# The first expert layer's combine weights: the product on VectorE in place of POOL

**Profiler page.** One profiled execution on the slowest core, in us unless ns is written; L12 is line 12 of the kernel. 1 busy time (PEld: TensorE's weight loads), 2 busy tenths in 40 slices (PEclk: granted clock), 3 DMA queues, 4 the chain that ended last, 5 costly groups with the idle time before them and its releaser, 6 DMA issues.

```text
span 1584.5 us, 29158 instructions
## 1 busy us (share of the span) xinstructions
PE 1495.0 (94%) x9433; PEld 1308.0 (83%) x9433; DVE 1124.1 (71%) x3031; ACT 745.2 (47%) x1967; POOL 505.5 (32%) x355
## 2 busy tenths in 40 slices
PE   7999999999999988999999999989899799998997
PEld 5989888888989876887888888878788688987886
DVE  5878787787878776555558677867977737442697
ACT  5666666665757543343442353325232534454221
POOL 3323222222323101432337424634673412000650
PEclk9999999999999999999999999999999899999999
DMA  7564646463655203665676557646565679798874
GB/s 268 199 218 172 245 172 221 152 236 141 241 182 200 87 1 118 190 195 181 197 217 216 154 181 217 196 160 192 173 210 169 217 271 290 246 298 261 287 260 143
DMA packets 129737, 315.87 MB, mean 199 GB/s; under 512 B 15968, under 2 KB 39216, under 8 KB 128608
## 3 DMA queue, kind: packets, MB, share of 16 engines
q1 hardware_dynamic: 125024, 301.95, 58.5%
q0 software_dynamic: 4608, 12.59, 2.4%
HBM read 225.35 MB, written 88.60 MB: 198 GB/s over the span
## 4 chain that ended last, share of the span: by engine, by line
PE 46%; issue 22%; DVE 13%; POOL 12%; ACT 5%; DMA 2%; SPq 1%; DVEq 0%; ACTq 0%; POOLq 0%
PE psum L511 40%; POOL act_sb L836 6%; POOL mix L854 3%; POOL xs L866 2%; PE psum L1732 2%; DVE s_sb L1314 1%; PE psum L1743 1%; ACT p_sb L968 1%; PE psum L1722 1%; PE psum L1968 1%; ACT kT_hi L927 1%; DVE s_sb L1312 1%; POOL square_sum L858 1%; DVE kT_lo L1196 1%; DVE pT_lo L1329 1%
## 5 line engine op out<-in xcount | busy, mean ns | idle before, releaser
L511 PE MATMUL psum<-xT_hi,gu_w 128*128 128x512 f32 x1088 | 374.7, 404 | 11.7 <-DVE act_sb L1463 11.4
L836 POOL TENSOR_TENSOR act_sb<-act_sb,comb 128x512 f32<-128x512 f32 x96 | 158.6, 1652 | 382.4 <-DVE act_sb L1463 382.4
L511 PEld LDWEIGHTS psum<-xT_hi,gu_w 128*128 128x128 f32 x1088 | 206.8, 190 | 65.2 <-DVE act_sb L1463 13.4
L1009 ACT ACTIVATE gated<-psum 128x512 f32<-128x512 f32 (+1 forms) x138 | 82.5, 598 | 377.8 <-PE psum L511 375.4
L1463 DVE TENSOR_TENSOR act_sb<-psum,gated 128x512 f32<-128x512 f32 (+1 forms) x138 | 94.9, 688 | 176.4 <-PE psum L511 167.5
L511 PE MATMUL psum<-xT_lo,gu_w 128*128 128x512 f32 x544 | 216.6, 398 | 0.0
L790 POOL TENSOR_TENSOR split_stage<-raw_stage,split_stage 128x768 fp32r<-128x768 f32 x56 | 103.1, 1841 | 352.4 <-ACT split_stage L917 352.4
L511 PEld LDWEIGHTS psum<-d_w,act_hi 128*128 128x128 f32 (+1 forms) x1104 | 150.7, 189 | 13.4 <-issue 1.5
L511 PE MATMUL psum<-d_w,act_hi 128*128 128x256 f32 (+1 forms) x1104 | 155.1, 283 | 0.0
L966 ACT ACTIVATE p_sb<-s_sb,neg_max 128x128 f32<-128x128 f32 x128 | 51.6, 403 | 171.8 <-DVE neg_max L1314 171.8
L511 PEld LDWEIGHTS psum<-xT_lo,gu_w 128*128 128x128 f32 x544 | 103.3, 190 | 19.1
(11 more groups left out here) (257 smaller groups left out, 4026.3 us busy)
## 6 DMA issues: line engine op xcount, KB each, us to landing
gu_w<-w_split SPq DMA_DIRECT2D x138, 512.0 KB, 3.9
w_split<-split_stage SPq DMA_DIRECT2D x56, 768.0 KB, 4.0
d_w<-w_split SPq DMA_DIRECT2D x138, 256.0 KB, 4.1
bw<-l_w SPq DMA_DIRECT2D x63, 496.0 KB, 3.7
xs<-zeros SPq DMA_DIRECT2D x21, 1280.0 KB, 7.4
raw_stage<-w_all SPq DMA_DIRECT2D x56, 384.0 KB, 4.5
decay_all<-decay_dram SPq DMA_DIRECT2D x32, 384.0 KB, 5.2
in_w<-w_split SPq DMA_DIRECT2D x40, 256.0 KB, 4.2
```

Source lines behind the costliest of these rows:

```text
L511: last = nc.tensor.matmul(out_ap, w, m, start=start and n == 0, stop=stop and n == len(pairs) - 1, **kw)
L836: pool.tensor_tensor(act_sb[:, s % 2, :], act_sb[:, s % 2, :], comb[:, comb_block(s) % 2, :], ALU.mult).then_inc(comb_done, 1)
L1009: act.activation(gated[to, s % 2, :], psum[0:to.stop - to.start, G_BANK, :], ACT.Silu).then_inc(gated_ready, 1)
```

**Starting point.**

| what | value |
|---|---|
| median of 3 runs | 1584.48 us (1583.87 to 1586.47) |
| the profiled execution | 1586.65 us, its span 1584.5 us |
| mean granted clock of TensorE | 0.989 |
| busy, share of the span | PE 94%, DVE 71%, ACT 47%, POOL 32% |
| chain that ended last | PE psum L511 40%, POOL act_sb L836 6%, POOL mix L854 3% |
| TensorE's waits, 640 to 1195 us | act_sb L1463 7.6 us in 7, x L1217 2.9 us in 1, conv L1512 2.9 us in 2 |
| VectorE's waits for TensorE at L1463, 640 to 1195 us | 137.3 us in 61 |
| DVE act_lo L1469, 640 to 1195 us | 98, mean 855 ns |
| DVE mix L1534 (scan), 640 to 1195 us | 24, mean 2619 ns |

**Reference program.**

```python
def _L0_ffn_ref(hidden_states, gate_w, wg, wu, wd, sg, su, sd):
    x = hidden_states.reshape(-1, HID)                   # HID = 256
    scores = jax.nn.sigmoid(x @ gate_w)                  # 32 experts
    topk_w, topk_i = jax.lax.top_k(scores, TOP_K)        # TOP_K = 6
    topk_w = topk_w / (jnp.sum(topk_w, axis=-1, keepdims=True) + 1e-20)
    combine = jnp.sum(jax.nn.one_hot(topk_i, N_EXP, dtype=topk_w.dtype) * topk_w[..., None], axis=1)
    g = jnp.einsum('td,edf->tef', x, wg)
    u = jnp.einsum('td,edf->tef', x, wu)
    act = jax.nn.silu(g) * u
    routed = jnp.einsum('tef,efd,te->td', act, wd, combine)
    shared = jax.nn.silu(hidden_states @ sg) * (hidden_states @ su) @ sd
    return routed + shared
```

**Change tried.** POOL's `combine` goes, with its call in the list of ticks. VectorE has had a `combine` for the last layer's steps; it now does those of the first layer too, right behind the step's activation, and the wait for POOL's last combine goes. ScalarE's rounding waits for `comb_done` as before.

```diff
@@ block.gpsimd
-            def combine(s):
-                pool.wait_ge(t_ready, s + 1)
-                pool.wait_ge(comb_loaded[comb_block(s) % 2], comb_landed(comb_block(s)))
-                pool.tensor_tensor(act_sb[:, s % 2, :], act_sb[:, s % 2, :], comb[:, comb_block(s) % 2, :], ALU.mult).then_inc(comb_done, 1)
-
...
             for i, t in enumerate(TICKS):
-                if t.gate is not None and t.gate < BREAK and not shared(t.gate):
-                    combine(t.gate)
                 for q in ROUTED_QUADS:
@@ block.vector
             def combine(s):
-
-                if s == BREAK + L1["lead"]:
-                    dve.wait_ge(comb_done, combed(BREAK))
                 dve.wait_ge(t_ready, s + 1)
                 dve.wait_ge(comb_loaded[comb_block(s) % 2], comb_landed(comb_block(s)))
                 dve.tensor_tensor(act_sb[:, s % 2, :], act_sb[:, s % 2, :], comb[:, comb_block(s) % 2, :], ALU.mult).then_inc(comb_done, 1)
...
                 if t.gate is not None:
                     activate(t.gate)
-                    if t.gate >= BREAK and not shared(t.gate):
+                    if not shared(t.gate):
                         combine(t.gate)
                 if t.high is not None:
                     low_half(t.high)
```

**Effect.** The kernel needs nearly the same time, 0.24% less.

The kernel takes 1579.9 us (median of 8 runs, 1577.99 to 1583.49), against 1584.17 us before (median of 8 runs taken with them): a ratio of 0.9976, with a 95% interval from 0.9966 to 0.9985, or 4.3 us less. The profiled execution took 1579.85 us, its span is 1578.1 us. Single runs of a kernel lie up to 8 us apart (1580.08 to 1588.46 us in 20 later runs of the kernel before), so the two profiled spans, 6.4 us apart, overstate the difference.

A forecast was written before the change was run, and what follows sets the result against it. TensorE was taken to set the pace in the first expert layer, with about 11 us of holes from 1000 to 1150 us. About ten waiting steps give 4 us, nothing elsewhere: 1584.5 - 4 = 1580.5 us, range 1574 to 1587 us.

The forecast's parts named there:

- the late part: First expert layer, 1000 to 1150 us: TensorE shows holes, VectorE busy 40.3 of 50 us; 4 us gain forecast.
- the early part: Early in the first expert layer: TensorE busy 49.86 of 50 us, VectorE 25.4; no change forecast.
- Main cause: First expert layer: POOL's multiplication holds VectorE back about 1.1 us wherever work without a PSUM operand follows it.
- the mix products start earlier: Loaded steps: POOL's mix product no longer waits 1.67 us for its turn, helping VectorE's next activation come earlier.
- About ten loaded steps with 0.4 to 1 us each: Late part: VectorE reaches the next activation 0.4 to 1 us earlier; about ten steps with TensorE waiting give 4 us.
- This moves nothing: Early part: VectorE's added multiplications of about 0.69 us fit beside TensorE, at no cost.
- The way to slower: Twenty or so loaded steps: new multiplication becomes 2 us behind mix products, TensorE waits 8 us more, 1592 us; slower 0.17.
- The forecast's bound: TensorE's holes from 1000 to 1150 us, about 11 us in all, of which 4 us were to be gained.

**Why the prediction was right, and where a step of it missed.**

The forecast was 1580.5 us (1574 to 1587) and faster by over 0.2% as the likeliest; the kernel took 1579.9 us, 0.24% less. The time and its direction were right. The reason given was right in kind, but two terms were mis-sized, and they cancelled: the late part gained 6.0 us and not 4, and the early part, put at nothing, lost 2. That the sum came out within 1 us is luck.

Steps are counted from 0 to 103, each from one activation of VectorE (`act_sb<-psum,gated`) to the next; the fourth quad is steps 78 to 103. A step is called full where VectorE has no gap in it.

- **Main cause, as forecast in kind.** The product on POOL was no load on POOL that anyone waited for; it held up VectorE, directly and by making POOL late, in the few steps in which TensorE waits for VectorE. By the steps, the gain is 3.7 us in one of these and 2.3 us in the rest of the fourth quad, less 2 us that VectorE's new product cost in the quads ahead. While POOL reads SBUF, a VectorE operation with two SBUF operands stands still, and some with one: in the step that gains most, VectorE's `act_lo` took 3.97 us before and 0.68 us after, `score` 2.49 and 0.23 us, the new product 1.84 us. That is 3.7 us in all, and the step went from 12.61 to 8.93 us. With a product of the same size on POOL whose result nobody uses, the new kernel took 1627.0 us; with a fill of the same length, which reads nothing, 1585.1 us. The Trainium skill states this in SBUF — State Buffer, section "SBUF: two separate sides": the pair of ports is an exclusive lock held for the whole instruction, and a VectorE operation with two SBUF inputs contends only with a GpSimd operation that reads SBUF. The trace agrees for two SBUF inputs: during the fill `act_lo` took 0.68 us, during mix products it stood.
- **The queue counts too, and by another way than forecast.** The forecast had the mix products start earlier and counted that as part of VectorE's earlier arrival. With POOL filling an unused tile at the place of its old product, the kernel took the kernel before's time (1585.1 us against 1584.6 us). Step by step that is 3.4 us over the kernel after. Of these, 0.8 us in steps 0 to 30 are no lateness but the fill's own hold on VectorE operations with one SBUF operand (`var` 0.47 us against 0.17 us). In the fourth quad it is 2.4 us, nearly all of it in the step from 93 to 94, where a late mix product fell on VectorE's full step. TensorE waited only 0.3 us for the mix products themselves. In that step, of the 3.68 us gained 2.15 us go with the queue (11.08 against 8.93 us) and 1.53 us with the rest. So lateness is a part of the gain of about 2 us; that it alone undoes the gain is not shown.
- **"About ten loaded steps with 0.4 to 1 us each" missed.** The forecast took ten steps in which TensorE waits as 4 us, the low end of what its own two numbers give (4 to 10 us), and gave no reason for that end. The fourth quad gained 5.98 us, and 3.68 us of that in one step, in which VectorE chooses experts and has no gap, so that TensorE waits for it. With the fourth quad's 24 products alone moved the kernel took 1579.9 us, 3.8 us less than before.
- **"This moves nothing" in the early part missed.** The forecast took 66 us more work on VectorE as free there, as it was busy for half of the time. Mean busy time (25.4 of 50 us) hid three full steps: where VectorE chooses a quad's experts it works without a gap from one activation to the next, and its 0.69 us product made steps 10, 19 and 28 longer by 0.73 us each; steps 0 to 30 lost 1.87 us in all. With the first three quads' 72 products alone moved the kernel did not change (1583.65 against 1583.70 us): it paid 1.9 us there and took 2.5 us less in the fourth quad, of which half is a collision undone at its first step and half a shorter stretch at the lower TensorE clock. What fails is an average over 50 us taken as room in every step.
- **The way to slower was real, but cheaper than feared.** The forecast's way to a slower kernel had the new product stand behind POOL's mix products in some twenty steps. It does: 16 of the 96 took over 1 us, up to 2.59 us, and 92 of them took 80.7 us against 66 us forecast for 96. On balance the late part still gained, as in the full step the new product took 1.84 us where 5.55 us of standing went. Without any product the kernel took 1576.7 us, so VectorE's products cost 3.2 us and POOL's had cost 7.8 us.

The forecast's bound, 11 us of holes of TensorE from 1000 to 1150 us, held: with 1.67 and 1.31 us from 1050 to 1100 us, these holes went from 10.8 to 7.3 us. The whole fourth quad, which reaches beyond them on both sides, gained 6.0 us, and 2 us were spent elsewhere.

Two things stay open: why the fill costs 4.9 us by the medians and 3.4 us by the steps of the layer, and what part of the 1.53 us in the full step is the hold of POOL's product alone, as that product cannot be moved in time without moving the queue.

**What to carry to other kernels.**

Before moving an elementwise operation between POOL and VectorE, look for VectorE operations whose time is well above the least of their form, and at what POOL ran just then: a POOL operation that reads SBUF can cost VectorE about its own length, and one that makes POOL's queue late can cost it again later. Read the price step by step and not from the busy share of a stretch: 0.69 us more was free in most of the 96 steps and paid in full in the few in which VectorE had no gap, as steps 10, 19 and 28. The best place for the work can differ by phase, but moving a part of it shifts POOL's queue for the rest: with the last 12 products alone moved, a mix product fell on another VectorE operation and cost 1.33 us. And before a difference between two traces is put down to the change or to chance, compare the granted clock of that stretch.

**What the runs showed of the hardware that was not expected.**

- A VectorE operation that waits can stand through two POOL operations that follow each other at once. `act_lo` (start 1129.25 us in the record) stood through a mix product that is recorded as starting after it (1129.59 us) and through the product behind that (end 1132.66 us), and took 3.97 us; with only the first three quads' products moved it took 3.96 us in the same step. It is no rule. `y_lo`, recorded from 1003.36 us while POOL's product ran (1002.92 to 1004.59 us), ended 0.55 us after that product, and the mix product that follows at once took 2.27 us, 0.42 us over its median. So here VectorE did get in between (kernel before):

```profile
1004.55 2.27 POOL L854 TENSOR_TENSOR mix<-mix,gram 128x768 f32<-128x768 f32 x1
```

  By the Trainium skill's page SBUF — State Buffer, section "SBUF: two separate sides", the operation that starts first gets the pair. Here `y_lo` is recorded as starting before the mix product, and had it first; `act_lo` is recorded as starting before its mix product too, and had it last. The records, which on POOL are rough, cannot show who started first.
- A recorded time on POOL can hold a wait for data. The mix product took 1.85 us in the median before and up to 3.31 us. These long ones are recorded as starting at once behind the operation ahead, while the scan whose result they read still ran: one began at 834.33 us, the scan ended at 835.98 us, and the mix product ended 1.64 us later. With the fill the scan itself took its shortest time (1.75 us) and the mix product still 2.98 us. So they do not show that VectorE held POOL up.
- A fill of 128x1840 by POOL took 1.64 us, as long as a product of 128x512 (1.67 us). It left VectorE's work with two SBUF operands at its shortest times, and held operations with one: `var` (128x4) took 0.47 us during the fill, 1.26 us during POOL's product before, and 0.17 us with neither.
